# Resident first norm, projections over 11 steps, an earlier second norm, and late ternary casts on ScalarE

**Profiler page.** The page is one execution under the profiler, slowest core; times in us unless marked ns, Lnnn a source line. Parts: engine busy times, 40 slices in busy tenths (PEclk is TensorE's granted clock), DMA queues, the critical chain, the costliest instruction groups (busy, mean ns, idle before and its releaser), DMA issues.

```text
span 1662.7 us, 28160 instructions; the slowest of 8 cores (1648.8 to 1662.7 us)
## 1 busy us (share of the span) xinstructions
PE 1414.6 (85%) x9702; PEld 957.0 (58%) x9702; DVE 1153.4 (69%) x1835; ACT 998.7 (60%) x1293; POOL 368.6 (22%) x329
## 2 busy tenths in 40 slices
PE   0347989988799899988857769799999999999997
PEld 0233334433344344433324658588889888889886
DVE  4456888786755667567766879867777777777562
ACT  2245777776567777777763316675756556665541
POOL 7000100000054665551023545100101010101011
PEclk9878999999899999999977979999999999999999
DMA  9443565755445453535643344431505060504043
GB/s 288 121 140 113 174 189 177 210 183 168 147 143 157 141 176 140 160 119 193 195 151 106 117 125 154 129 126 33 147 7 173 1 178 1 176 4 130 24 127 116
DMA packets 88364, 222.76 MB, mean 134 GB/s; under 512 B 8480, under 2 KB 37408, under 8 KB 88224
## 3 DMA queue, kind: packets, MB, share of 16 engines
q1 hardware_dynamic: 86496, 214.66, 40.6%
q0 software_dynamic: 1728, 6.29, 2.3%
HBM read 206.24 MB, written 20.97 MB: 137 GB/s over the span
## 4 chain that ended last, share of the span: by engine, by line
PE 59%; DVE 21%; issue 7%; DMA 6%; ACT 4%; POOL 2%; SPq 1%; DVEq 1%; POOLq 0%; ACTq 0%
PE psS L1099 11%; PE psV L1228 11%; PE psS L1107 11%; PE psV L711 10%; PE psS L692 8%; PE psP L392 3%; DMA wm<-wmodT 3%; PE psP L330 3%; DVE Dt L723 2%; DVE Dt L731 2%; DMA stg<-wd 1%; DVE Rt L735 1%; DVE mab L1086 1%; DVE Rt L734 1%; DVE vq L1180 1%
## 5 line engine op out<-in xcount | busy, mean ns | idle before, releaser
L699 ACT ACTIVATE PT<-psS 128x1024 bf16<-128x1024 f32 x512 | 507.1, 1025 | 186.2 <-PE psS L692 182.2
L692 PE MATMUL psS<-Qz,Kz 128*128 128x512 bf16 x1024 | 315.9, 391 | 41.4 <-POOL Qz L379 21.9
L711 PE MATMUL psV<-PT,Vt 128*128 128x512 bf16 x1024 | 293.2, 390 | 19.0 <-DVE Rt L735 19.0
L1099 PE MATMUL psS<-hq,tg 128*128 128x256 bf16 x2048 | 248.9, 276 | 17.7 <-DVE hq L926 17.7
L1107 PE MATMUL psS<-hq,tu 128*128 128x256 bf16 x2048 | 247.0, 274 | 15.2 <-DVE gup L1073 15.2
L1228 PE MATMUL psV<-gq,dt 128*128 128x256 bf16 x2048 | 234.1, 275 | 14.4 <-ACT gq L1187 8.4
L1099 PEld LDWEIGHTS psS<-hq,tg 128*128 128x128 fp8e4 x2048 | 202.2, 99 | 43.9 <-issue 18.6
L1228 PEld LDWEIGHTS psV<-gq,dt 128*128 128x128 fp8e4 x2048 | 201.5, 99 | 41.7 <-issue 16.9
L1107 PEld LDWEIGHTS psS<-hq,tu 128*128 128x128 fp8e4 x2048 | 200.9, 98 | 42.1 <-issue 17.7
L692 PEld LDWEIGHTS psS<-Qz,Kz 128*128 128x128 bf16 x1024 | 93.4, 99 | 180.9 <-issue 108.9
L711 PEld LDWEIGHTS psV<-PT,Vt 128*128 128x128 bf16 x1024 | 101.2, 100 | 152.6 <-issue 43.3
(11 more groups left out here) (129 smaller groups left out, 1572.7 us busy)
## 6 DMA issues: line engine op xcount, KB each, us to landing
stg<-wg SPq DMA_DIRECT2D x64, 512.0 KB, 6.1
stg<-wu SPq DMA_DIRECT2D x64, 512.0 KB, 5.6
stg<-wd SPq DMA_DIRECT2D x64, 512.0 KB, 4.1
dt<-td SPq DMA_DIRECT2D x64, 512.0 KB, 4.9
wm<-wmodT SPq DMA_DIRECT2D x48, 512.0 KB, 10.0
xin<-x SPq DMA_DIRECT2D x16, 512.0 KB, 11.3
xr<-xT SPq DMA_DIRECT2D x32, 256.0 KB, 3.7
x2d<-xr SPq DMA_DIRECT2D x32, 256.0 KB, 2.0
```

What stands on the lines that cost most here:

```text
L692: ins = PE.e.matmul(bankS(2 * b + hd), Kz[c % 2][hd][:, kt * 128:(kt + 1) * 128], Qz[g % 3][hd], start=True, stop=True)
L699: exp_tok[s] = s_free[b] = S.did(S.e.activation(PT[s % NPT], psS[:, b * 1024:(b + 1) * 1024], AF.Exp, scale=0.125))
L711: ins = PE.e.matmul((psA, psD)[hd], Vt[c % 3][:, vo:vo + 128], PT[s % NPT][:, hd * 512:(hd + 1) * 512], start=(kt == 0), stop=(kt == 15))
L1099: ins = PE.e.matmul(bankS(b)[:, o_ * 256:(o_ + 1) * 256], tg[:, w:w + 128], hq[g % 2][:, db * 256:(db + 1) * 256], start=(db == 0), stop=( ...
```

**Old kernel.**

- device time, median of 3: 1670.46 us (1666.13 to 1807.87)
- the profiled execution's own time: 1664.23 us
- its span (the slowest core): 1662.7 us
- spans of the 8 cores: 1648.8 to 1662.7 us, granted clock 0.951 to 0.962
- busy share: PE 85%, DVE 69%, ACT 60%, POOL 22%
- exponentials (L699, ACT): 512 x 1025 ns, 507.1 us
- one POOL pass on a 128 x 1024 tile (L574): 1267 ns
- one weight piece reduced on DVE (L555): 1213 ns

**Reference program.**

```python
mod = (silu(c) @ wmod).reshape(8, 6, 1, 1024)
sa, ca, ga, sb, cb, gb = (mod[:, i] for i in range(6))
ga, gb = (sign(g) * maximum(abs(g), 0.25) for g in (ga, gb))     # sign(0) = 1
h = layernorm(x) * (1 + ca) + sa                # x: 8 x 2048 x 1024
x = x + ga * attention(h, W_qkv)                # 16 heads of 64, softmax over 2048
h = layernorm(x) * (1 + cb) + sb
x = x + gb * ffn(h, w_gate, w_up, w_down)       # inner 4096
# ffn: every matmul quantizes its input per token to 127 levels and its
# weight to -1, 0, 1 times mean(abs(w)); silu(gate) * up, then down
```

**Patch.** The 16 tiles of `x` get places of their own instead of sharing 8, so no load waits for a transpose. They lie where `PT` and `stg` are used later. The first four tiles are loaded first of all, then `c` and the first 16 `wmod` tiles, then the other twelve. The statistics and the normalization of blocks 1 to 3 are put ahead of the projections that they used to alternate with, and the normalization of these blocks is on POOL. The constants are loaded from ACT's queue, and the projection weights ahead of POOL's memsets. In attention, the queued projections are spread over 11 steps of a group instead of 15. The second norm begins once the last projection is out of the queue, from step 464 at the earliest, instead of at step 480, with four more empty stages. Background pieces start at no step from 470 on, where they started at steps 0 and 8 of the last two groups; those that are left go to `emit_A`, with a shorter lead, and from the end of attention on their casts are on ACT. A background load is not issued while its buffer has still to be read. The row sums of a weight's absolute means are taken on DVE at least three steps ahead of the matmul that adds them up, no longer right before it. The first loads of the down weights wait for their own pieces only.

```diff
@@ -121,7 +121,8 @@
     o = 3
     tg = at("tg", o, [128, 32768], FP8)
     tu = at("tu", o + 32, [128, 32768], FP8)
-    xin = [at("xin%d" % i, o + 4 * i, [128, 1024], F32) for i in range(8)]
+    xin = [at("xin%d" % i, (o, o, 145, 173)[i // 4] + 16 * (i // 4 == 1) + 4 * (i % 4),
+              [128, 1024], F32) for i in range(16)]
     wm = [at("wm%d" % i, o + 32 + 4 * i, [128, 1024], F32) for i in range(6)]
     cB = at("cB", o + 56, [128, 1024], F32)
     mjunk = at("mjunk", o + 60, [128, 1024], F32)
@@ -195,11 +196,9 @@
     f_c = Flow(nc, "const")
     for dst, src in [(cst, cst_d), (ident, identf_d), (onesf, onesf_d), (onesb, onesb_d),
                      (bswap, bswap_d)]:
-        f_c.go(Y, dst, src)
-    t_const = f_c.go(Y, cB, bass.AP(c_d.tensor, 0, [[0, 128], [1, D]]))
+        t_const = f_c.go(S, dst, src)
     for lane in (V, S, PE, G):
         lane.need(t_const)
-    t_silc = S.did(S.e.activation(cB, cB, AF.Silu))
 
 
     f_wm = [Flow(nc, "wm%d" % i) for i in range(6)]
...
@@ -407,6 +406,9 @@
             return t
         job(16, needs, mm, after, 8.0)
 
+    load_wqk(0)
+    load_wv(0)
+    load_wqk(1)
     for i in range(3):
         G.did(G.e.memset(Vt[i], 1.0))
     for i in range(3):
@@ -421,20 +423,19 @@
             G.need(ones_tok)
 
 
-    load_wqk(0)
-    load_wv(0)
-    load_wqk(1)
-    f_x = [Flow(nc, "x%d" % i) for i in range(8)]
-    x_tok, x_free = {}, [None] * 8
+    f_x = [Flow(nc, "x%d" % i) for i in range(16)]
+    x_tok = {}
 
     def x_load(t):
-        Y.need(x_free[t % 8])
-        x_tok[t] = f_x[t % 8].go(Y, xin[t % 8], x_d[t * 128:(t + 1) * 128, :])
-
+        x_tok[t] = f_x[t].go(Y, xin[t], x_d[t * 128:(t + 1) * 128, :])
+
+    for t in range(4):
+        x_load(t)
+    t_cB = Flow(nc, "cB").go(Y, cB, bass.AP(c_d.tensor, 0, [[0, 128], [1, D]]))
     for k in range(6):
         mod_load(k)
-    for t in range(4):
-        x_load(t)
+    S.need(t_cB)
+    t_silc[0] = S.did(S.e.activation(cB, cB, AF.Silu))
     bankS_free = [None] * 4
     bns_t = [None]
     stat_t, norm_t = {}, {}
...
@@ -451,19 +452,25 @@
         S.need(a)
         var4 = bass.AP(bnm.tensor, 1, [[8, 128], [2, 4]])
         mu4 = bass.AP(bnm.tensor, 0, [[8, 128], [2, 4]])
-        sd = S.did(S.e.activation(rstd[:, 0:4], var4, AF.Sqrt, bias=cst[:, 0:1]))
-        V.need(sd, norm_t.get(n - 1))
-        rs = V.did(V.e.reciprocal(rstd[:, 4:8], rstd[:, 0:4]))
+        r = rstd[:, 12 * n:12 * n + 12]
+        sd = S.did(S.e.activation(r[:, 0:4], var4, AF.Sqrt, bias=cst[:, 0:1]))
+        V.need(sd)
+        rs = V.did(V.e.reciprocal(r[:, 4:8], r[:, 0:4]))
         V.need(rs)
         bns_t[0] = stat_t[n] = V.did(V.e.scalar_tensor_tensor(
-            rstd[:, 8:12], mu4, -1.0, rstd[:, 4:8], ALU.mult, ALU.mult))
+            r[:, 8:12], mu4, -1.0, r[:, 4:8], ALU.mult, ALU.mult))
+
+    on_pool = (1, 2, 3)
 
     def normalize(n):
-        S.need(stat_t[n])
+        (G if n in on_pool else S).need(stat_t[n])
         for i in range(4):
-            xs = xin[(n * 4 + i) % 8]
-            norm_t[n] = S.did(S.e.activation(xs, xs, AF.Identity, scale=rstd[:, 4 + i:5 + i],
-                                             bias=rstd[:, 8 + i:9 + i]))
+            xs = xin[n * 4 + i]
+            scale, bias = (rstd[:, 12 * n + 4 + 4 * j + i:12 * n + 5 + 4 * j + i] for j in range(2))
+            if n in on_pool:
+                norm_t[n] = G.did(G.e.tensor_scalar(xs, xs, scale, bias, ALU.mult, ALU.add))
+            else:
+                norm_t[n] = S.did(S.e.activation(xs, xs, AF.Identity, scale=scale, bias=bias))
 
     def turn(n):
 
...
@@ -486,56 +493,69 @@
                 V.need(tp, t_avec)
                 bankS_free[b] = last[1] = V.did(V.e.tensor_scalar(
                     dst, bankS(b), avec[:, db:db + 1], modv[:, db:db + 1], ALU.mult, ALU.add))
-        for i in range(4):
-            x_free[(n * 4 + i) % 8] = tp
-        if n < 2:
-            for i in range(4):
-                x_load(8 + n * 4 + i)
-        if n == 1:
-            for k in range(16, 22):
-                mod_load(k)
-        PE.need(last[0], last[1])
+        turned[n] = tp
+        ready[n] = list(last)
+
+    turned, ready = {}, {}
 
     def project(n):
+        PE.need(*ready[n])
         norm_k = job_qk(0, 1, n)
+        if n:
+            norms.pop()()
         job_v(0, 2 * n)
-        norm_k()
-        norm_q = job_qk(0, 0, 0) if n == 3 else None
-        job_v(0, 2 * n + 1)
-        if norm_q:
+        if n < 3:
+            norms.append(norm_k)
+            job_v(0, 2 * n + 1)
+        else:
+            norm_k()
+            norm_q = job_qk(0, 0, 0)
+            job_v(0, 7)
             norm_q()
         run_jobs(1e9)
 
-    for k in range(6, 12):
-        mod_dot(k - 6)
-        mod_load(k)
-    for t in range(4, 8):
-        x_load(t)
+    norms = []
     stats(0)
     normalize(0)
-    for k in range(12, 16):
-        mod_dot(k - 6)
-        mod_load(k)
-    for k in range(10, 16):
+    for k in range(16):
         mod_dot(k)
+        if k < 10:
+            mod_load(k + 6)
+        elif k == 10:
+            for t in range(4, 16):
+                x_load(t)
     V.need(modt[15])
     t_avec = V.did(V.e.tensor_scalar(avec, modv[:, 8:16], 1.0, None, ALU.add))
+    for k in range(16, 22):
+        mod_load(k)
     turn(0)
-    for n in range(4):
-        if n < 3:
-            stats(n + 1)
-            normalize(n + 1)
-        project(n)
-        if n < 3:
-            turn(n + 1)
+    stats(1)
+    normalize(1)
+    project(0)
+    stats(2)
+    normalize(2)
+    turn(1)
+    stats(3)
+    normalize(3)
+    turn(2)
+    project(1)
+    turn(3)
+    project(2)
+    project(3)
+    x_done = turned[3]
+
+    LAST = 32 * 16
+    step = 0
 
 
     f_st = [Flow(nc, "stg%d" % i) for i in range(4)]
-    st_free = [None] * 4
+    st_free = [x_done] * 4
     st_n = [0]
+    st_held = [False] * 4
     tern_tok = {}
     mean_tok = [None, None, None]
     p1_last = [None]
+    td_tok = {}
     f_td = [Flow(nc, "tdo%d" % i) for i in range(2)]
     bg = deque()
 
...
@@ -585,27 +608,40 @@
                 dst = (tg, tu)[m][:, k * 1024:(k + 1) * 1024]
             else:
                 dst = tdo[k % 2]
-                V.need(f_td[k % 2].tok())
-            V.need(st["p1"])
+            lane = S if step >= LAST else V
+            if m == 2:
+                lane.need(f_td[k % 2].tok())
+            lane.need(st["p1"])
             if m == 0:
-                V.need(x_free[7])
-            t = V.did(V.e.tensor_scalar(dst, stg[b], -RND, None, ALU.add, saturate=False))
+                V.need(x_done)
+            if lane is S:
+                t = S.did(S.e.activation(dst, stg[b], AF.Identity, bias=cst[:, 2:3],
+                                         saturate=False))
+            else:
+                t = V.did(V.e.tensor_scalar(dst, stg[b], -RND, None, ALU.add, saturate=False))
+            st_held[b] = False
             st_free[b] = tern_tok[(m, k)] = t
             if m == 2:
                 Y.need(t)
-                f_td[k % 2].go(Y, td_d[:, k * 1024:(k + 1) * 1024], tdo[k % 2])
+                td_tok[k] = f_td[k % 2].go(Y, td_d[:, k * 1024:(k + 1) * 1024], tdo[k % 2])
         return load, [p1, p2]
 
     scale_tok = [None, None, None]
 
+    sum_tok = {}
+
+    def sum_rows(m):
+
+        V.need(mean_tok[m])
+        sum_tok[m] = V.did(V.e.reduce_sum(mstat[:, 4 * m + 2:4 * m + 3],
+                                          macc[:, m * 32:(m + 1) * 32], axis=AX))
+
     def job_scale(m):
 
         ms = mstat[:, 4 * m:4 * m + 4]
 
         def needs():
-            V.need(mean_tok[m])
-            t = V.did(V.e.reduce_sum(ms[:, 2:3], macc[:, m * 32:(m + 1) * 32], axis=AX))
-            PE.need(t)
+            PE.need(sum_tok[m])
 
         def mm(i, bank):
             return PE.e.matmul(bank[:, 0:1], onesf, ms[:, 2:3], start=True, stop=True), 0.5
@@ -632,16 +668,16 @@
     for m in range(2):
         for k in range(32):
             bg.append(piece_mean(m, k))
-    bg.append((lambda: None, [lambda: job_scale(0)]))
+    bg.append((lambda: None, [lambda: sum_rows(0), lambda: job_scale(0)]))
     for k in range(24, 48):
         bg.append(piece_mod(k))
-    bg.append((lambda: job_scale(1), [vec_b]))
+    bg.append((lambda: None, [lambda: sum_rows(1), vec_b, lambda: job_scale(1)]))
     for m in range(2):
         for k in range(32):
             bg.append(piece_tern(m, k))
     for k in range(32):
         bg.append(piece_mean(2, k))
-    bg.append((lambda: None, [lambda: job_scale(2)]))
+    bg.append((lambda: None, [lambda: sum_rows(2), lambda: job_scale(2)]))
     for k in range(32):
         bg.append(piece_tern(2, k))
     later = deque()
@@ -660,7 +696,7 @@
         if start:
             credit[0] += 1
             ahead[0] = start
-        if credit[0] and bg and under[0] < 4:
+        if credit[0] and bg and under[0] < 4 and not st_held[st_n[0] % 4]:
             credit[0] -= 1
             under[0] += 1
```

(25 more changed lines are left out.)

**Effect.** Run time went down by 4.3%.

The changed kernel takes 1596.28 us (median of 4 runs, 1589.67 to 1601.74), against 1669.61 us for the kernel before in the same runs: ratio 0.9566, 95% interval 0.9505 to 0.9627. That is 73 us or 4.3% less. The four times fall in two pairs, near 1590 and near 1601 us, and the profile is of the fastest; so a difference of ratios to this kernel is uncertain by about 10 us, and the traces say more of where the time went.

A forecast was written before the change was run, and what follows sets the result against it. The prediction took a chain, not an engine, to bound the start, and PE after it. Its terms, 29 (start) + 10 (attention) + 8 (hand-over), sum to 47 us, from 1670 to about 1624 us, range 1600 to 1650 us.

The forecast's parts named there:

- The term for attention: In attention, projections over 11 steps make queries ready before their group; half of PE's 21.9 us wait counted, 10 us won.
- denser projections: In attention, they push PE above the pace of the exponentials mid-group, so only half of the query waits was counted.
- The start: Before the first score product: weights earlier, blocks 1 to 3 normalized while PE works; scores near 116 us, 29 us won.
- The scale: At the start, weights no longer stand behind the second four x tiles, so the scale should come about 5 us earlier.
- after that PE is the limit: At the start, once the scale is there, PE sets each block's pace, estimated at 13 to 15 us.
- the three intervals between the blocks' transposes: At the start, three block periods of 22 to 23 us were to shrink by 8 us each.
- The hand-over: Between attention and feed-forward: second norm some five steps earlier, four more empty stages, no background piece on DVE; 8 us won.
- more pieces in the first gate/up blocks: In the first feed-forward blocks more pieces are left, but their casts leave DVE for idle ACT; 0 to 3 us won.
- The strongest way to the other side: Projections cost 1 us a group over 28 groups, later pieces 15 us in first feed-forward blocks: 1666 us; within 2% 0.26.

**Why the prediction found the places and two thirds of the gain.**

**The main cause.** Over half of the 73 us lies in attention (42 us in the traces), and the largest single part of it is the pace of 11 steps. With that one number changed in the kernel before, the time fell by 24 us and attention by 25.5; with it set back in the changed kernel, the time rose by 29 and attention by 35. At 15 steps the next group's query comes out of its projection at the group's last steps. Its norm must still pass DVE and two POOL passes before the next scores, and PE, which works in program order, does nothing else meanwhile. One such place of the kernel before, on PE's timeline (start us, us, instruction, idle time before it):

```profile
531.43 0.38 PE L351 MATMUL psP<-sqn,b_swap 128*128 128x512 bf16 x1
...
533.80 0.38 PE L351 MATMUL psP<-sqn,b_swap 128*128 128x512 bf16 x1
536.56 0.59 PE L692 MATMUL psS<-Qz,Kz 128*128 128x512 bf16 x2 [2.37 <-POOL Qz L379]
```

The query's norm is the first of the two, and POOL's second pass on its rows ends at 536.4, 5.0 us later: DVE first copied a key block and made one ternary cast. In the same place of the changed kernel the chain is as long but begins earlier:

```profile
490.29 0.38 PE L350 MATMUL psP<-sqn,b_swap 128*128 128x512 bf16 x1
...
496.98 0.38 PE L728 MATMUL psS<-Qz,Kz 128*128 128x512 bf16 x1
```

POOL's second pass ends at 495.0, 4.7 us after the norm, and the next group's scores, 6.7 us after it, find the rows ready.

Nine such waits, 17.6 us, lie behind the first score before, and none with the pace alone. That lateness is enough to cost this much, with the other projections where they are, is shown by holding the query's norm back at a pace of 11: 61 us slower than the changed kernel, with 45 to 56 us of these waits.

**The term for attention was 10 us and is 42.** Three errors are in it.

First, the prediction took half of the 21.9 us that PE waits for queries, because denser projections were thought to push PE above the pace of the exponentials. No run shows such a cost in total: with the pace alone all of these waits but the first (4.3 us, before the very first score) are gone, and attention is 25.5 us shorter. Where the heavier steps do show, in groups with V projections queued, it is nearly a draw (22.5 us before and 22.4 after in one, 24.7 and 25.4 in another).

Second, only the waits were priced. Of the 25.5 us, 17.6 are waits and 8 are less busy time of PE for the same matmuls (642.5 to 634.3 us, medians of the eight cores). About 2 of these 8 us are clock: PE's stretches at the granted clock of 0.50, which is the 1.2 GHz level, add up to 52 us of attention before and 48 with the pace alone. What the other 6 us are was not shown. With the query's norm held back the clock does become a large price: 72 us of attention at 0.50 against 30 in the changed kernel, so some 21 us lost beside 46 us of longer waits, together a little more than the 61 us by which attention grew. Right after a wait of 7.09 us the clock was 0.50, and a score pair took 1.01 us instead of 0.59. The Trainium skill (TensorE: Matmul & The Clock Gate, "What's actually happening") says that throttled is the default state and that activity releases the throttle; this trace agrees: from 541.6 us on, after 5 us of work, a pair takes 0.6 us again.

Third, the background rules (no load into a tile that has still to be read, and a weight's row sums taken well ahead of the matmul that adds them up) got no term at all for attention. PE waited 20.6 us before for `mstat`, the row sums, in three places, all inside attention, and two of them lie in the two groups that took 28 and 29 us where their neighbours took 20 to 25. The third is the longest, and the clock is at its lower level behind it:

```profile
871.35 0.56 PE L611 MATMUL psP<-mstat,ones_f 128*128 128x1 f32 x2 [10.38 <-DVE mstat L607]
871.77 1.01 PE L692 MATMUL psS<-Qz,Kz 128*128 128x512 bf16 x2
```

With those rules alone attention fell by 8.9 us, at a pace of 15. At a pace of 11 they are worth about 15: attention takes 704 us with the pace alone and 689 with all but the hand-over's changes, while the new start moved it by less than 1. So the 42 us are 25.5 for the pace, 15 for the rules on top and 1.4 for the hand-over. The last of the two long groups went from 29.1 to 23.8 by the rules alone; the other needed both rules and pace (28.4 to 27.1, 26.7 and, with both, 21.5), which a sum of separate effects cannot give.

**The start was sized at 29 us and is 14 to 18.** The scale did come 5 us earlier, as forecast. Two steps failed. The first is "after that PE is the limit": the three intervals between the blocks' transposes were to shrink by 8 us each and shrank by -1, 11 and 11, 21 in all. In the changed kernel PE waited 29.9 us in three places for DVE's evictions of `hA`. The first wait, 19.4 us, is the one for the weights; the other two, 5.2 and 5.3 us, came in blocks 1 and 2, because the next block's statistics (about 6 us) stand ahead of those evictions in DVE's program. Only from 92 us on does a block go at PE's pace, about 11.5 us, and that holds a wait of 2.1 us for DVE's key copies. What moved off the chain was ACT's normalization (four passes, 4.6 us, ahead of the squares that the key's norm needs); the statistics stayed on it. The second step is one that the prediction put at nothing: what follows the last transposes grew from 19 to 28 us, because the projections of two blocks now stand there and not of one. 5 and 21 less 9 make about 16 us.

**The hand-over was sized at 8 us; against the kernel before, its gap is 13 us shorter.** With the norm's old start, the old pieces, the longer lead and the casts back on DVE the changed kernel was 12 us slower by the ratios and 17 in the traces (the start left out), and its gap between the last score and the first gate matmul went from 2 to 12 us. The prediction counted with more pieces in the first gate/up blocks at 0 to 3 us won, and named 15 us lost as its risk. What came of it is mixed. With the background rules alone these blocks grew by 11.6 us, chiefly by a longer wait for the first down weights (5.9 to 14.8 us). In the changed kernel that wait is still 12.2 us; the blocks take 162 us even so, as before, because PE waits less for the second block's normalized rows (10.4 to 6.2 us) and is busy 2 us less. How much of that is due to the casts on ACT, and how much to the earlier norm and the shorter lead, no run separates.

**The strongest way to the other side**, denser projections that cost 1 us a group, did not occur. By the ratios the parts measured one by one are 18 (start), 24 (pace), 12 (background rules) and 12 (hand-over), 66 of the 73 us, each uncertain by 5 to 13; the forecast sum was 29 + 10 + 8. The term for attention was a quarter of what came and that for the start almost twice; that the sum missed by only 26 us, and the range by 4, is in part luck, since the second error hid some of the first. The range was too narrow for a sum of which one term was known from a list of waits only.

**What to carry to other kernels.**

In a software pipeline, ask of each queued job when its whole chain has to be done, not when its matmuls fit best: the norm of the query has three operations on two other engines behind it, and a pace that ends its matmuls some steps earlier took out nine stalls. A wait on PE costs its length, and a long one also the matmuls at half the clock behind it. When work is moved off an engine to shorten a chain, look also at what stays in that engine's program ahead of the operation that the chain needs, and at what comes to stand behind the last link. Two changes that meet in the same places are not worth the sum of their parts: the pace won 25 us of attention alone and 35 with the background rules.

**What the runs showed of the hardware.**

A full-width add-and-cast to fp8 of a 128 x 1024 float tile took 1133 ns on ACT and 684 ns on DVE. The price of a wait on PE grew faster than its length. Of 73 waits for a query inside attention before, on the eight cores, none over 2.6 us, 13 were followed by a stretch at a granted clock of 0.50; with the query's norm held back it was about three quarters of 96, of 2.7 to 9.4 us. Waits of the same length differ: after the 2.37 us shown above the next pair of score matmuls took 0.59 us, and after another 2.37 us on the same core, at 733.7 us, the clock was 0.50 for 3.4 us. After the wait of 7.09 us it was 0.50 for the next 4 us.
